# Mixture-of-experts layer: slot rows transposed by the load, b1 inside W1, hidden layer split in two passes

## The edit

The slots are no longer loaded as rows: each batch is loaded by two transposing DMAs, one for the high and one for the low fp16 words, into `XT` (the same memory), and a third DMA loads slot id and gate into `META`. The transposes on TensorE and their copies on ScalarE are gone. The normalised rows carry a constant 1 in their last column; W1 has its last row subtracted from all others on GpSimd and that row replaced by b1, and the router's weights are shifted likewise by a matmul, with br as last row. The relu writes fp16 high parts straight from PSUM, in halves of 512 columns, and VectorE computes the low part from PSUM in one instruction per half. The hidden parts have four buffers.

```diff
+        XT = SLOT_ROWS[:, :, :].rearrange("p t w -> p (t w)").bitcast(f16)[:, 0:2 * MOE_TILES * TS].rearrange(
+            "p (s n) -> p s n", s=2)
+        META = sb("META", [P, MOE_TILES * SUB, 2])
-        Hf = KFflat.rearrange("p (u n) -> p u n", u=2)
-        Hs = QFflat.bitcast(f16).rearrange("p (u s n) -> p u s n", u=2, s=2)
+        Hs = [v.bitcast(f16).rearrange("p (u h s n) -> p u h s n", u=2, h=2, s=2)[:, u]
+              for v in (KFflat, QFflat) for u in range(2)]
...
-        def up_bank(u, c):
-            return bank[2 + 2 * u + c // 2][:, (c % 2) * TS:(c % 2 + 1) * TS]
+        def up_bank(t, h):
+            return bank[2 + 2 * (t % 2) + h]
...
+            for h, rows in enumerate(LAST_W1):
+                sp.dma_start(rows, bass.AP(w1.tensor, (h * E // 2 * D + D - 1) * HID,
+                                           [[0, P], [D * HID, E // 2], [1, HID]])).then_inc(s_w1, 16)
...
+            sp.wait_ge(s_w1, 16 * 3)
+            sp.dma_start(W1raw[D - 1:D], b1.unsqueeze(0)).then_inc(s_b1, 16)
...
             for i, (a, b) in enumerate(zip(LOADS, LOADS[1:])):
-                sp.dma_start(SLOT_ROWS[:, a * SUB:b * SUB, :], slots[:, a * SUB:b * SUB]).then_inc(s_load[i], 16)
+                for part in range(2):
+                    sp.dma_start(XT[:, part, a * TS:b * TS], slot_words[a * TS:b * TS, part * D:(part + 1) * D],
+                                 transpose=True).then_inc(s_load[i], 16)
+                sp.dma_start(META[:, a * SUB:b * SUB, :], slots[:, a * SUB:b * SUB, D:D + 2]).then_inc(s_meta[i], 16)
...
-            for t in (ident, upper, ones, ones32, bd_mask, head_mask, VA, XA):
+            for t in (ident, upper, ones, ones32, bd_mask, head_mask, VA, XA, XN):
...
+            pool.wait_ge(s_w1, 16 * 3)
+            for e in range(E):
+                h = e * 2 // E
+                last = G.tensor_tensor(W1raw[0:D - 1, e, :], W1raw[0:D - 1, e, :],
+                                       LAST_W1[h][0:D - 1, e - h * E // 2, :], ALU.subtract)
+            last.then_inc(s_w1s, 1)
...
+            act.wait_ge(s_wrf, 1)
+            nc.scalar.copy(WrS[:], bank[6][:, 0:E]).then_inc(s_wrc, 1)
...
-            def copy_rows(t, u):
-                act.wait_ge(m_T, t + 1)
-                wait(act, m_up, t - 1)
-                nc.scalar.copy(XTS[:, u, :], rows_bank(t, u)[:, 0:TS]).then_inc(m_xT, 1)
-
-            def relus(t):
-                u, e = t % 2, expert_of(act, packed, t)
-                act.wait_ge(m_up, t + 1)
-                wait(act, m_split, t - 1)
-                for c in range(HCH):
-                    last = nc.scalar.activation(Hf[:, u, c * TS:(c + 1) * TS], up_bank(u, c), ACT.Relu,
-                                                bias=b1s[:, ds(e, 1), c:c + 1].rearrange("p a c -> p (a c)"))
-                last.then_inc(m_h, 1)
+            def hidden_hi(t):
+                wait(act, m_down, t - 3)
+                for h in range(2):
+                    act.wait_ge(m_up, 2 * t + h + 1)
+                    nc.scalar.activation(Hs[t % 4][:, h, 0, :], up_bank(t, h)[:], ACT.Relu).then_inc(m_hi, 1)
...
-            def split(t):
-                u = t % 2
-                dve.wait_ge(m_h, t + 1)
-                wait(dve, m_down, t - 1)
-                V.tensor_copy(Hs[:, u, 0, :], Hf[:, u, :]).then_inc(s_hi16, 1)
-                dve.wait_ge(s_hi16, t + 1)
-                V.tensor_tensor(Hs[:, u, 1, :], Hf[:, u, :], Hs[:, u, 0, :], ALU.subtract).then_inc(m_split, 1)
+            def hidden_lo(t, h):
+                dve.wait_ge(m_hi, 2 * t + h + 1)
+                V.scalar_tensor_tensor(Hs[t % 4][:, h, 1, :], up_bank(t, h)[:], 0.0, Hs[t % 4][:, h, 0, :],
+                                       ALU.max, ALU.subtract).then_inc(m_lo, 1)
...
+                if t in LOADS:
+                    dve.wait_ge(s_meta[LOADS.index(t)], 16)
...
+            pe.wait_ge(s_router_w, 32)
+            mm(bank[6][:, 0:E], shift[:], Wr_sb[:], start=True, stop=False)
+            mm(bank[6][:, 0:E], last_row[0:1, :], br_row[0:1, :], start=False, stop=True).then_inc(s_wrf, 1)
...
-            def rows(t):
-                u = t % 2
-                if t in LOADS:
-                    pe.wait_ge(s_load[LOADS.index(t)], 16)
-                wait(pe, m_xT, t - 1)
-                for part in range(2):
-                    for i in range(SUB):
-                        at = (part * SUB + i) * P // 2
-                        last = nc.tensor.transpose(
-                            rows_bank(t, u)[:, at:at + P // 2].bitcast(f16),
-                            slot_tile(words, t, i, 1)[:, :, part * D:(part + 1) * D].rearrange("p a d -> p (a d)"), identh[:])
-                last.then_inc(m_T, 1)
...
             def up(t):
-                u = t % 2
+                if t in LOADS:
+                    pe.wait_ge(s_load[LOADS.index(t)], 32)
                 e = expert_at[t] = expert_of(pe, packed, t)
-                pe.wait_ge(m_xT, t + 1)
-                wait(pe, m_h, t - 1)
-                xh = XTS[:, u, 0:TS // 2].bitcast(f16)
-                xl = XTS[:, u, TS // 2:TS].bitcast(f16)
+                xh, xl = (XT[:, part, t * TS:(t + 1) * TS] for part in range(2))
                 for c in range(HCH):
-                    to, hi, lo = up_bank(u, c), weights(W1h, e, c), weights(W1l, e, c)
+                    if c % 2 == 0:
+                        wait(pe, m_lo, 2 * (t - 2) + c // 2 + 1)
+                    to = up_bank(t, c // 2)[:, c % 2 * TS:(c % 2 + 1) * TS]
+                    hi, lo = weights(W1h, e, c), weights(W1l, e, c)
                     mm(to, lo, xh, start=True, stop=False)
                     mm(to, hi, xl, start=False, stop=False)
                     last = mm(to, hi, xh, start=False, stop=True)
-                last.then_inc(m_up, 1)
+                    if c % 2 == 1:
+                        last.then_inc(m_up, 1)
...
             step(16, 0, after_kv=lambda: up(0))
-            rows(1)
-            step(17, 1, lambda: (rows(2), up(1)))
-
-            pe.wait_ge(base_ready, NBATCH)
+            step(17, 1, lambda: up(1))
+
             for t in range(2, MOE_TILES + 2):
-                if live(t + 1, MOE_TILES):
-                    rows(t + 1)
                 if live(t, MOE_TILES):
                     up(t)
                 down(t - 2)
```

More of the change, by code:

```diff
@@ L82, in program @@
         W2h, W2l = sb("W2h", [P, E, HCH, D], f16), sb("W2l", [P, E, HCH, D], f16)
+        LAST_W1 = [w[:, :, :, :].rearrange("p e c a -> p (e c a)").bitcast(f32).rearrange(
+            "p (e h) -> p e h", h=HID) for w in (W2h, W2l)]
         PREFILL = sb("PREFILL", [P, PRE, ROWW])
@@ L116, in program @@
         Wq_sb, Wk_sb, Wv_sb, Wo_sb = (sb(n, [P, D]) for n in ("Wq_sb", "Wk_sb", "Wv_sb", "Wo_sb"))
-        Wr_sb, br_sb = sb("Wr_sb", [P, E]), sb("br_sb", [P, E])
+        Wr_sb, WrS = sb("Wr_sb", [P, E]), sb("WrS", [P, E])
+        br_row = sb("br_row", [P, E])
         R_sb = sb("R_sb", [P, M])
         bqk_sb = sb("bqk_sb", [P, 2])
-        b1_sb, b1s = sb("b1_sb", [P, E, HCH]), sb("b1s", [P, E, HCH])
         b2_sb = sb("b2_sb", [P, E, D])
@@ L148, in program @@
         O_sb, OT_sb = sb("O_sb", [P, NJ * NC, HC * HD]), sb("OT_sb", [P, NJ * P])
-        mx1, mx2, mx3 = sb("mx1", [P, 4]), sb("mx2", [P, 4]), sb("mx3", [P, 3])
+        mx1, mx2, mx3 = sb("mx1", [P, 4]), sb("mx2", [P, 4]), sb("mx3", [P, 2])
         m3, m3b = sb("m3", [P, 1]), sb("m3b", [P, P])
@@ L154, in program @@
         neg1 = sb("neg1", [P, 1])
-        XTS = sb("XTS", [P, 2, TS])
         bank = [ctx.enter_context(nc.psum_tensor(f"bank{i}", [P, 512], f32)) for i in range(8)]
@@ L162, in program @@
         psOut = psO[:, 0:NJ * NC * KVW].rearrange("p (c w) -> p c w", w=KVW)
-        s_router_w, s_early, s_late, s_w = (sem(n) for n in (
-            "router_weights", "early_weights", "late_weights", "expert_weights"))
+        s_router_w, s_early, s_late, s_w1, s_w2 = (sem(n) for n in (
+            "router_weights", "early_weights", "late_weights", "expert_w1", "expert_w2"))
+        s_wrf, s_wrc, s_w1s, s_b1 = (sem(n) for n in (
+            "router_shifted", "router_shifted_copied", "w1_shifted", "b1_in_w1"))
         s_x = [sem(f"x_chunk{i}") for i in range(4)]
@@ L180, in program @@
         s_load = [sem(f"slots_loaded{i}") for i in range(len(LOADS) - 1)]
+        s_meta = [sem(f"slot_ids_loaded{i}") for i in range(len(LOADS) - 1)]
         s_dve, s_pool, s_act = sem("dve_step"), sem("pool_step"), sem("act_step")
@@ L191, in program @@
         m_yraw = sem("y_ungated")
-        (m_T, m_xT, m_up, m_h, m_split, m_down, m_y) = (sem(n) for n in (
-            "slot_rows_transposed", "slot_rows_copied", "up_done", "hidden_ready", "hidden_split",
-            "down_done", "y_ready"))
+        (m_up, m_hi, m_lo, m_down, m_y) = (sem(n) for n in (
+            "up_done", "hidden_hi_ready", "hidden_lo_ready", "down_done", "y_ready"))
         s_mread = sem("maxima_read")
@@ L198, in program @@
```

(130 more changed lines are left out.)

## The computation

```python
# x: (16, 256, 128); T = 4096 tokens, D = 128; 16 heads, 32 features each; E = 8 experts, HID = 512, top 2
def attention(x, Wq, bq, Wk, bk, Wv, bv, Wo, bo, R):
    q, k, v = x @ Wq + bq, x @ Wk + bk, x @ Wv + bv          # split into heads
    q, k = (elu(q @ R) + 1) / 16, (elu(k @ R) + 1) / 16
    out = (q @ (k.T @ v)) / maximum(q @ k.sum(tokens), 1e-6)
    return out @ Wo + bo
def ffn(x, Wr, br, W1, b1, W2, b2):
    logits, idx = top_k(x @ Wr + br, 2)
    dense_gates = scatter(softmax(logits), idx)
    h = relu(einsum('td,edh->teh', x, W1) + b1)
    y = einsum('teh,eho->teo', h, W2) + b2
    return einsum('te,teo->to', dense_gates, y)
xn = layernorm(x)
return x + attention(xn, ...) + ffn(xn, ...)
```

## Baseline

| what | value |
|---|---|
| median of 3 runs | 327.03 us (326.83 to 336.89) |
| profiled execution | 325.89 us, span 324.1 us |
| TensorE busy | 274.7 us (85%) |
| VectorE busy | 261.9 us (81%) |
| ScalarE busy | 164.4 us (51%) |
| GpSimd busy | 165.9 us (51%) |
| granted TensorE clock, mean | 0.964 |

### One profiled run, no edit

The page is one execution under the profiler, slowest core; times in us unless marked ns, Lnnn a source line. Parts: engine busy times, 40 slices in busy tenths (PEclk is TensorE's granted clock), DMA queues, the critical chain, the costliest instruction groups (busy, mean ns, idle before and its releaser), DMA issues.

```text
span 324.1 us, 8404 instructions
## 1 busy us (share of the span) xinstructions
PE 274.7 (85%) x2700; PEld 255.2 (79%) x2701; DVE 261.9 (81%) x536; ACT 164.4 (51%) x357; POOL 165.9 (51%) x187
## 2 busy tenths in 40 slices
PE   0396899899999999999998899999999999994000
PEld 0226898899999999999998699999999999994000
DVE  2746859989988988888778399999999999996084
ACT  0316428555444436666684556666666666561000
POOL 7106000001777777787700047787787787777200
PEclk9999999999999999999999999999999999999555
DMA  5999900000111111111179701111111111010399
GB/s 183 301 379 298 378 8 1 2 0 3 55 54 49 58 49 52 50 51 49 49 190 296 177 10 51 42 35 52 44 46 51 44 51 41 33 51 6 113 340 324
DMA packets 28822, 32.94 MB, mean 102 GB/s; under 512 B 5218, under 2 KB 19944, under 8 KB 28786
## 3 DMA queue, kind: packets, MB, share of 16 engines
q1 hardware_dynamic: 21616, 23.10, 22.4%
q0 software_dynamic: 4544, 8.47, 7.5%
q10 hardware_dynamic: 2626, 0.90, 1.2%
HBM read 16.57 MB, written 16.79 MB: 103 GB/s over the span
## 4 chain that ended last, share of the span: by engine, by line
PE 45%; DVE 35%; issue 8%; DMA 4%; ACTq 2%; ACT 1%; POOL 1%; DVEq 1%; POOLq 0%; SPq 0%
PE bank L877 15%; DVE QF L773 12%; DVE QF L771 8%; PE bank L915 6%; PE bank L957 6%; DVE WRAW L804 6%; PE bank L867 3%; PE bank L964 2%; PE bank L858 2%; DMA SLOT_ROWS<-expert_results 2%; ACTq L364 2%; DVE X L824 1%; DMA bo_rep<-in_L_attn_bo 1%; POOL expert_results L352 1%; DVE X L822 1%
## 5 line engine op out<-in xcount | busy, mean ns | idle before, releaser
L352 POOL DMA_INDIRECT expert_results<-WRAW,SLOT_ROWS x78 | 88.3, 1132 | 51.5 <-DVE WRAW L807 39.3
L345 POOL DMA_INDIRECT slot_rows<-SLOT_ROWS,slot_i x64 | 63.9, 999 | 65.7 <-issue 65.7
L471 ACT ACTIVATE KF<-bank,b1s 128x256 f32<-128x256 f32 x156 | 61.3, 476 | 39.7 <-PE bank L1032 39.1
L1045 PE MATMUL bank<-W2h,QF 128*128 x312 | 54.8, 219 | 1.6 <-DVE QF L773 1.6
L1046 PE MATMUL bank<-W2l,QF 128*128 x312 | 54.7, 219 | 0.0
L1047 PE MATMUL bank<-W2h,QF 128*128 x312 | 54.7, 219 | 0.0
L773 DVE TENSOR_TENSOR QF<-KF,QF 128x1024 f16<-128x1024 f32 x39 | 47.8, 1225 | 1.4
L915 PEld LDWEIGHTS bank<-VA,KF 128*128 128x128 f32 x256 | 42.8, 190 | 4.9 <-DVE W2l L656 1.0
L1030 PE MATMUL bank<-XTS,W1l 128*128 128x256 f16 x156 | 42.5, 273 | 0.0
L1032 PE MATMUL bank<-XTS,W1h 128*128 128x256 f16 x156 | 42.5, 273 | 0.0
L1031 PE MATMUL bank<-XTS,W1h 128*128 128x256 f16 x156 | 42.5, 273 | 0.0
(11 more groups left out here) (188 smaller groups left out, 630.9 us busy)
## 6 DMA issues: line engine op xcount, KB each, us to landing
slot_rows<-PREFILL SPq DMA_DIRECT2D x20, 260.0 KB, 3.1
WRAW<-in_L_ffn_W SPq DMA_DIRECT2D x2, 2048.0 KB, 12.9
SLOT_ROWS<-expert_results SPq DMA_DIRECT2D x16, 256.0 KB, 6.0
SLOT_ROWS<-slot_rows SPq DMA_DIRECT2D x3, 1300.0 KB, 14.1
X<-in_L_attn_x SPq DMA_DIRECT2D x4, 512.0 KB, 8.1
out<-X SPq DMA_DIRECT2D x8, 256.0 KB, 6.0
expert_results<-WRAW,SLOT_ROWS POOLq DMA_INDIRECT x78
slot_rows<-SLOT_ROWS,slot_i POOLq DMA_INDIRECT x64, 2.3
```

The source lines that it names most:

```text
L345: nc.gpsimd.indirect_dma_start(rows_dram, bass.IndirectOffsetOnAxis(ap=slot_i[:, c:c + 1], axis=0), XS[:, c // NT, c % NT, :], None).then_ ...
L352: nc.gpsimd.indirect_dma_start(y_dram, bass.IndirectOffsetOnAxis(ap=ids[:, t, D:D + 1], axis=0), YT[:, t, :], None, bounds_check=NO_ROW - ...
L471: last = nc.scalar.activation(Hf[:, u, c * TS:(c + 1) * TS], up_bank(u, c), ACT.Relu, bias=b1s[:, ds(e, 1), c:c + 1].rearrange("p a c -> p ...
L1045: mm(to, hl, hi, start=(c == 0), stop=False)
```

## On the chip

Run time went up by 2.6%.

The changed kernel takes 336.62 us (median of 4 runs, 333.3 to 338.06) where the kernel before takes 328.0 us (median of 4 runs, 326.83 to 336.89): a ratio of 1.026 with a 95% interval of 1.015 to 1.037. Medians here are of all runs; the ratios and their intervals leave out runs more than 1.5% above the fastest of their kernel, which showed a lower granted clock. The kernel became slower, by 1.5 to 3.7%, and the 318.4 us that were forecast were missed by 18 us. The profiled run took 336.1 us, its span is 334.4 us.

What follows compares the result with a forecast made beforehand. The prediction took TensorE to bound the expert stage at 2.64 us a tile for 2.86, GpSimd close behind, all else unchanged. 39 x 0.22 = 8.6 us off 327.0 gave 318.4 us, range 314 to 331.

Steps and rivals of the forecast that it cites:

- the 318.4 us that were forecast: Whole kernel: likeliest time, 327.0 - 8.6 us, range 314 to 331; chance of faster by over 2% 0.56.
- eight GpSimd subtractions fall into time when nothing waits for them: Ahead of the expert stage: GpSimd's subtractions on W1 were to add no time, like the folded router weights.
- the attention steps and the scatter of rows keep their times: Ahead of the expert stage: attention steps and GpSimd's scatter of rows were to take as long as before.
- the sum: Whole kernel: 327.0 - 8.6 = 318.4 us, the only saving being TensorE's faster pace in the expert stage.
- the 8.6 us that were expected of 39 tiles: Expert stage: TensorE loses four transposes a tile, 2.86 to 2.64 us; 39 x 0.22 = 8.6 us come off.
- GpSimd's two scatters were put at 2.56 us a tile: Expert stage: two scatters of 1.28 us each with issue time, just below TensorE, which was to set the pace.
- TensorE's 2.64: Expert stage: TensorE's time per tile in us without the transposes, 2.86 x 6144 / 6656.
- the strongest way to a slower kernel: Expert stage: transposing loads at a sixth of plain rate, TensorE waiting each batch, about 345 us; slower by over 2%: 0.26.

## Review

### Why the prediction was wrong

The main cause: GpSimd's eight subtractions of W1's last row, 10.9 us from 46.6 us on, slow VectorE; TensorE waits for VectorE, and its granted clock falls to half for 24 us. With the subtractions left out (the weights then lack the shift) the kernel took 322.89 us instead of 336.62. With them kept and TensorE's wait filled with idle matmuls it took 326.2 us. Added alone to the kernel before, they made the same VectorE instructions as slow, and the scatter of rows began 7.1 us later in the traced run.

- **The step that failed: "eight GpSimd subtractions fall into time when nothing waits for them", and with it that the attention steps and the scatter of rows keep their times.** Nothing waited for their result, but VectorE, which works beside them in the router, stood on TensorE's path. Three of its instructions that read SBUF alone and its normalisations took 0.8 to 1.4 us each for 0.3 to 0.6, 4.9 us more in all. By the Trainium skill, "SBUF — State Buffer", section "Who interferes with whom", a VectorE instruction with two SBUF inputs contends with a GpSimd instruction that reads SBUF, and a reduction doesn't on trn2. The trace agrees but for one instruction: 0.43 became 1.39 us for the product of two SBUF tiles, a reduction kept 0.42 us, an instruction with one input in PSUM kept 0.41 us; one two-input instruction at 49.03 us kept 0.42 us.
- **The clock was not in the sum.** TensorE, held up for 2.4 and 0.6 us near 55 us, got half the clock from 56 to 80 us. GpSimd's scatter of rows to the slots began 13.3 us late (93.0 us for 79.7); 4.6 us of that stayed when idle matmuls filled the wait, and the other 8.7 us are the clock's. The Trainium skill, "TensorE: Matmul & The Clock Gate", section "Part 1: The HAM clock gate", puts it that "the default state is throttled, and activity releases the throttle". The trace agrees at this place, 0.52 being granted right after a microsecond with no matmul at all, but not everywhere: in both kernels a wait of 3.2 us ahead of 34 us left the clock at 1.00, and the first 12 us, without a matmul, show 1.00 too. So the runs show that filling this wait kept the clock, and not which waits lose it.
- **More was lost ahead of the expert stage**, 5.4 us between the first row's scatter and the first result's, with the clock at half from 131 to 141 us and again near 200 us. Without the subtractions 4.0 us of it remained, with a fall at 175 us; thirteen idle matmuls in TensorE's waits there brought 321.38 down to 318.59 us. What made the clock fall at 131 us stays open: TensorE's only wait from 90 to 145 us is one of 0.44 us, and the kernel before has one of 0.43 us at the same instruction and kept 1.00.
- **The expert stage took off what was forecast, with one detail wrong.** From first to last scatter of results it takes 102.2 us for 110.8, the 8.6 us that were expected of 39 tiles, and the same 102.1 to 102.2 us in every traced run of the change. VectorE, which had next to no idle time there before, now waits for TensorE 0.5 us a tile. The detail: GpSimd's two scatters were put at 2.56 us a tile, below TensorE's 2.64. They take 2 x 102.2 / 77 = 2.65 us, and from 215 to 300 us GpSimd waits for VectorE 1.4 us in all. So the two are level, and it is likely, not shown, that a faster TensorE alone would bring nothing more.
- **What was named as the strongest way to a slower kernel was another one.** The transposing loads, put there at a sixth of the plain rate, were not waited for: they are issued from 176.8 to 204.4 us and land within 7.5 us, and from 186 to 300 us TensorE's waits are for VectorE, 3.5 us in all.

The parts add up: 13.3 + 5.4 - 8.6 = 10.1 us, and the span grew by 10.3 us.

### What to carry to other kernels

Work put on an idle engine is free only if it also leaves its neighbour alone: GpSimd arithmetic beside a stretch where VectorE feeds TensorE cost more than the whole change brought. A wait of two or three microseconds on TensorE has to be priced with the clock that it may cost, here 8.7 us on top of 4.6; but it need not cost it, as another of 3.2 us did not. So read the PEclk line first when a stage is longer with the same instructions. Where such a wait can't be avoided, idle matmuls in it can pay.

### What the runs showed of the hardware

- TensorE's granted clock fell to half for 24 us after waits of 2.4 and 0.6 us, for 10 us after waits of 1.7 and 0.8 us at the same place (the kernel before with the subtractions added), and not at all where 15 idle matmuls filled most of the waits, nor after the wait of 3.2 us near 32 us.
- The ten transposing loads with 256-byte rows ran with 163 to 186 GB/s in the three slices of the page that they fill, the plain loads of 520-byte rows with up to 296 GB/s in theirs.
- GpSimd, beside VectorE's work, subtracted two 127x512 fp32 tiles every 1.36 us.
